# A Mamba layer's step widths by one Softplus pass on ScalarE instead of three passes and a maximum on VectorE

### Which function is being tuned?

```python
def scan(u, delta, A, Bm):                        # 16 states per channel
    def step(h, inp):
        u_t, d_t, b_t = inp
        dA = jnp.exp(d_t[..., None] * A)          # decay
        h = h * dA + (u_t * d_t)[..., None] * b_t[:, None, :]
        return (h, h.sum(-1))
    ...
xn = layernorm(layernorm(x), ln_gamma, ln_beta)
u, z = jnp.split(xn @ in_proj_w, 2, axis=-1)
u = silu(causal_conv4(u, conv_w) + conv_b)
Bm = (u @ x_proj_w)[..., 16:]
delta = softplus(u @ dt_proj_w + dt_proj_b)       # the step widths
y = (scan(u, delta, -exp(A_log), Bm) + u * D_param) * silu(z)
s = y @ out_proj_w + layernorm(x)
g = silu(tanh(layernorm(x) @ weight @ aux_weight1 @ aux_weight2 + bias))
out = s * g                                       # x is (8, 4096, 1024)
```

### What does the change do?

The step widths are made by one ScalarE pass per half, Softplus with the bias `dt_proj_b`, from PSUM straight into `dl`. Relu, exponential and logarithm and their semaphores go, and so does VectorE's maximum. Both halves stand behind the decay of state 8 in nearly all pairs, one after the other; before, the six ScalarE passes stood between the decays of states 6 to 10, and the two maxima behind the scans of states 9 and 10. Many entries of other pieces in the step tables are moved by one or two states.

```diff
 STEP = {
-    "d": (4, 5), "rl": (6, 7), "ex": (7, 8), "ln": (8, 10), "dd": (9, 10),
-    "e": (10, 11), "eo": (11, 12), "m": (10, 11), "mo": (11, 12),
+    "d": (4, 5), "sf": (8, 8), "e": (10, 11), "eo": (11, 12), "m": (10, 11),
+    "mo": (11, 12), "u": (12, 12), "uo": (13, 14), "z": (14, 15),
...
-            def sp_relu(d, p):
-                filled(h, p, "d", d)
...
-                h.activation(sp[:, p, :], main[p], AF.Relu,
-                             bias=dtc[:, d % NJ:d % NJ + 1],
-                             scale=-1.0).then_inc(a_rl, 1)
-
-            def sp_exp(d, p):
-                h.wait_ge(a_rl, 2 * d + p + 1)
-                h.activation(sp[:, p, :], sp[:, p, :], AF.Exp,
-                             bias=cl(C_CL), scale=-1.0).then_inc(a_ex, 1)
-
-            def sp_ln(d, p):
-                h.wait_ge(a_ex, 2 * d + p + 1)
-                h.activation(sp[:, p, :], sp[:, p, :], AF.Ln,
-                             bias=cl(C_ONE)).then_inc(a_ln, 1)
+            def widths(d, p):
+                filled(h, p, "d", d)
+                if d >= 2:
+                    h.wait_ge(a_da, S * (d - 1))
+                    h.wait_ge(g_w, d - 1)
+                elif d == 0:
+                    h.wait_ge(d_fbs, 16)
+                h.activation(dl[:, d % 2, p * HT:(p + 1) * HT], main[p],
+                             AF.Softplus, bias=prmv(P_DTB + d % NJ)
+                             ).then_inc(e_b[p], 1)
...
                     for p in range(2):
-                        for r in due(q, s, "rl", p):
-                            sp_relu(r + 1, p)
-                        for r in due(q, s, "ex", p):
-                            sp_exp(r + 1, p)
-                        for r in due(q, s, "ln", p):
-                            sp_ln(r + 1, p)
+                        for r in due(q, s, "sf", p):
+                            widths(r + 1, p)
```

More of the change, by code:

```diff
@@ L21 @@
 EPS = 1e-5
-CLAMP = 20.0
 P_CB, P_DTB, P_GAM, P_BET, P_D = 0, 16, 32, 40, 48
-C_ONE, C_CL, C_RT = 0, 1, 2
+C_RT = 0
 W1 = NK * 128
@@ L28 @@
 STEP = {
[5 rows of a table removed]
[4 rows of a table added]
 NEXT = {
     "z": (4, 4), "zo": (5, 6), "e": (5, 6), "eo": (6, 7), "d": (6, 7),
[3 rows of a table removed]
[2 rows of a table added]
 LAST = {
     "u": (-2, -1), "uo": (0, 0), "v": (0, 0), "vs": (1,), "x": (3,),
[3 rows of a table removed]
+    "xo": (5,), "d": (6, 7), "sf": (8, 8), "e": (14, 15), "eo": (13, 14),
+    "m": (12, 13), "mo": (14, 15)}
 MORE = [
[14 rows of a table removed]
-MNEXT = [
[13 rows of a table removed]
-MLAST = [
[15 rows of a table removed]
[12 rows of a table added]
+MNEXT = [
[10 rows of a table added]
+MLAST = [
[12 rows of a table added]
 EARLY = (1, 2, 3, 4, 6, 7, 8, 9, 11, 12, 13, 14)
@@ L132, in has @@
         return NQ - NJ < q < NQ
-    if key in ("d", "rl", "ex", "ln", "dd"):
+    if key in ("d", "sf"):
         return 0 <= q < NQ - 1
@@ L323, in build_program @@
         prm = sb("prm", [128, 64], F32)
-        cells = sb("cells", [128, 4], F32)
+        cells = sb("cells", [128, 2], F32)
         cw = sb("cw", [128, 4 * NJ], F32)
@@ L328, in build_program @@
         cwl = sb("cwl", [128, 4 * NJ], F32)
-        dtc = sb("dtc", [128, NJ], F32)
         gam = sb("gam", [128, NK], F32)
@@ L365, in prmv @@
             return prm[:, i:i + 1]
-        def cl(i):
-            return cells[:, i:i + 1]
         bank = [psf[:, i * HT:(i + 1) * HT] for i in range(8)]
@@ L463, in build_program @@
         d_tl = d_br
-        a_rl, a_ex, a_ln = sem("a_rl"), sem("a_ex"), sem("a_ln")
         g_w, g_b, a_da, v_h, a_hs = (sem(n) for n in (
@@ L967, in _ @@
         def _(h):
-            h.memset(cl(C_ONE), 1.0)
-            h.memset(cl(C_CL), CLAMP)
             h.memset(cells[:, C_RT:C_RT + 2], -0.5)
@@ L1065, in _ @@
                 v_xp, 1)
-            h.tensor_scalar(dtc[:], prm[:, P_DTB:P_DTB + NJ], -1.0, CLAMP,
-                            ALU.mult, ALU.add).then_inc(v_xp, 1)
             for i in range(NJ):
@@ L1098, in _ @@
                         last.then_inc(v_fb, 1)
[L1100 to L1110, removed]
             def gate(q):
@@ L1125, in apply @@
                 return h.tensor_tensor(g, src, g, ALU.mult)
-            for p in range(2):
-                delta(0, p)
             for q in range(NQ):
@@ L1150, in _ @@
                         gate(r)
-                    for p in range(2):
-                        for r in due(q, s, "dd", p):
-                            delta(r + 1, p)
                     for k in range(2):
@@ L1277, in v_copy @@
                 filled(h, p, "v", i)
-                read_out(h, p, "d", i - NJ + 1)
+                if i > 2 * NJ:
+                    h.wait_ge(a_v, i // NJ - 1)
                 h.activation(sp[:, p, :], main[p], AF.Copy).then_inc(
@@ L1335, in _ @@
             h.activation(an, an, AF.Exp).then_inc(a_c, 1)
[L1336 to L1341, removed]
+            for p in range(2):
+                widths(0, p)
             for p in range(2):
```

### What does the profiler show before the change?

The page is one execution under the profiler, slowest core; times in us unless marked ns, Lnnn a source line. Parts: engine busy times, 40 slices in busy tenths (PEclk is TensorE's granted clock), DMA queues, the critical chain, the costliest instruction groups (busy, mean ns, idle before and its releaser), DMA issues.

```text
span 2911.4 us, 37804 instructions; the slowest of 8 cores (2894.5 to 2911.4 us)
## 1 busy us (share of the span) xinstructions
PE 2315.2 (80%) x10048; PEld 949.8 (33%) x10048; DVE 2636.6 (91%) x1584; ACT 2071.1 (71%) x2703; POOL 2452.1 (84%) x846
## 2 busy tenths in 40 slices
PE   5876878777877788787887888888678788788879
PEld 3442333333332333333332333333223333333324
DVE  6858999999979999999979999999889999999992
ACT  5767777778767777777767777777666776676661
POOL 5769999998869888888868888888778898899882
PEclk9998999999998999999988999999888999999989
DMA  8776333344234322322133222221125432443345
GB/s 229 219 209 161 82 88 81 83 94 94 58 88 145 84 80 73 96 61 69 59 108 132 80 80 80 73 64 65 61 97 184 154 116 86 139 130 95 111 130 190
DMA packets 164981, 314.93 MB, mean 108 GB/s; under 512 B 77455, under 2 KB 79887, under 8 KB 163096
## 3 DMA queue, kind: packets, MB, share of 16 engines
q1 hardware_dynamic: 162776, 286.04, 31.0%
q0 software_dynamic: 2000, 26.48, 5.6%
HBM read 261.74 MB, written 101.59 MB: 125 GB/s over the span
## 4 chain that ended last, share of the span: by engine, by line
DVE 30%; PE 27%; issue 18%; ACT 17%; POOL 4%; DMA 3%; DVEq 1%; SPq 0%; ACTq 0%; POOLq 0%
DVE hb L1144 25%; PE psf L1517 9%; ACT psf L1365 8%; PE psf L1586 6%; POOL pbf L1875 4%; PE psf L1572 3%; PE psf L1621 2%; DVE dl L1107 2%; PE psf L1645 2%; ACT L1365 2%; PE psf L1536 2%; DVE yb L1120 2%; ACT uc L1271 1%; ACT zr L1250 1%; ACT sp L1315 1%
## 5 line engine op out<-in xcount | busy, mean ns | idle before, releaser
L1875 POOL TENSOR_TENSOR pbf<-wu,brep 128x2048 bf16<-128x2048 bf16 x511 | 2073.0, 4068 | 249.5 <-DVE hb L1144 233.3
L1144 DVE TENSOR_TENSOR_SCAN hb<-psf,hst,pbf 128x1024 bf16<-128x1024 f32 x768 | 1746.4, 2331 | 83.3 <-ACT psf L1365 80.4
L1365 ACT ACTIVATE psf<-dl,aneg 128x1024 f32<-128x1024 f32 x1024 | 1133.6, 1113 | 403.7 <-DVE hb L1144 397.6
L1586 PE MATMUL psf<-hb,idb 128*128 128x512 bf16 x2048 | 586.0, 417 | 356.7 <-DVE hb L1144 355.6
L1572 PE MATMUL psf<-uc,wdt 128*128 128x512 bf16 x2032 | 506.4, 412 | 146.7 <-ACT uc L1271 98.2
L1144 DVE TENSOR_TENSOR_SCAN hb<-psf,pbf 128x1024 bf16<-128x1024 f32 x256 | 567.2, 2270 | 51.7 <-ACT psf L1365 34.6
L1586 PEld LDWEIGHTS psf<-hb,idb 128*128 128x128 bf16 x2048 | 186.5, 104 | 716.4 <-issue 605.3
L1517 PE MATMUL psf<-xh,win 128*128 128x512 bf16 x1536 | 365.4, 387 | 7.1 <-ACT uc L1271 7.1
L1572 PEld LDWEIGHTS psf<-uc,wdt 128*128 128x128 bf16 x2032 | 208.5, 104 | 438.6 <-issue 245.9
L1536 PE MATMUL psf<-upre,cdg 128*128 128x512 bf16 x1024 | 232.4, 379 | 0.0
L1517 PEld LDWEIGHTS psf<-xh,win 128*128 128x128 bf16 x1536 | 152.1, 99 | 199.5 <-issue 34.5
(11 more groups left out here) (121 smaller groups left out, 1851.9 us busy)
## 6 DMA issues: line engine op xcount, KB each, us to landing
wdt<-wdt_sp SPq DMA_DIRECT2D x64, 512.0 KB, 4.3
win<-win_sp SPq DMA_DIRECT2D x48, 512.0 KB, 3.5
lnx<-x_tm SPq DMA_DIRECT2D x38, 512.0 KB, 4.6
brep<-b_sp SPq DMA_DIRECT2D x32, 512.0 KB, 7.0
yb_sp<-yb SPq DMA_DIRECT2D x63, 256.0 KB, 3.5
out_tm<-lnx SPq DMA_DIRECT2D x26, 512.0 KB, 5.7
cdg<-cd_sp SPq DMA_DIRECT2D x48, 256.0 KB, 3.0
sz_sp<-zr SPq DMA_DIRECT2D x48, 256.0 KB, 2.8
```

The source lines that it names most:

```text
L1144: h.tensor_tensor_scan(hb[:, m % 8, :], decays(m), pbf[:, m // 2 % 3, s % 2, :], 0.0 if c == 0 else hst[:, j, s:s + 1], ALU.mult, ALU.add) ...
L1365: h.activation(decays(m), dl[:, q % 2, :], AF.Exp, scale=aneg[:, q % NJ, s:s + 1]).then_inc(a_da, 1)
L1586: x = h.matmul(yps[:, p * HT:(p + 1) * HT], idb[:], hb[:, m % 8, p * HT:(p + 1) * HT], start=(s == 0), stop=False)
L1875: h.tensor_tensor(pbf[:, m // 2 % 3], wu[:, q % 2, None, :].broadcast_to([128, 2, TS]), brep[:, 2 * k:2 * k + 2, :], ALU.mult).then_inc(g_ ...
```

### What were the times without the change?

| what | value |
|---|---|
| time, median of 3 runs (lowest to highest) | 2913.92 us (2911.39 to 2947.67) |
| profiled execution | 2912.9 us, span of the slowest core 2911.4 us |
| VectorE (DVE) busy | 2636.6 us, 91% |
| GpSimd (POOL) busy | 2452.1 us, 84% |
| TensorE (PE) busy | 2315.2 us, 80% |
| ScalarE (ACT) busy | 2071.1 us, 71% |
| scans waiting for a decay (DVE hb L1144 <- ACT psf L1365) | 115.0 us in 80 waits |
| chain that ended last | VectorE 30%, TensorE 27%, issue 18%, ScalarE 17% |

### What was expected?

The prediction took VectorE to bound the stretch that the change touches. From 2913.9 us it took 92.9 us for the maxima and added 20 us for the ScalarE lump, giving 2841 us, range 2815 to 2890.

### What happened to the run time?

The kernel now needs 1.3% less time.

The changed kernel takes 2876.64 us (median of 5 runs) against 2913.92 us before: ratio 0.9874, 95% interval 0.9838 to 0.9911. It is 37 us faster, where 73 us had been forecast. One run of the change took 2975.26 us with four of its cores at a lower granted clock; the ratio leaves such runs of both kernels out.

A forecast was written before the change was run, and what follows sets the result against it.

The forecast's parts named there:

- VectorE bounds the stretch: In the stretch changed, VectorE is the limit: busy 2636.6 of 2911.4 us, waiting only 115.0 us for ScalarE's decays.
- 92.9 us leave VectorE's queue: The 128 maxima leave VectorE's in-order queue, and their 92.9 us should leave the kernel's time.
- ScalarE's sum hardly moves, and the work comes in a lump of two loads and two passes: ScalarE loses 267.8 us, gains 90 us of passes and 164 us of loads, in lumps of 4.0 us without a decay.
- The lump "fits or misses by a few tenths", 20 us: ScalarE's lump and decay 9 end near 1016.0, scan 9 starts about 1015.8; charged 0.3 us a block, 20 us.
- Earlier release of the banks "can only help TensorE": The halves are read out of PSUM earlier, which can only help TensorE; no size given.
- more than 2% faster: The outcome class for the whole kernel given the most weight, chance 0.66.
- The way to slower: Lump doesn't fit (late second half or dearer Softplus): scans stall 158 us, time about 2979 us; slower by over 2%: 0.07.

### Why was the prediction half right?

**The main cause.** The change is 37 us faster because it takes 80 us out of VectorE's queue, and only 37 because some 36 us come back as scans that wait for decays (115.0 us before, 151.0 after). The main part of that is one thing: the load of the exponential's table behind Softplus starts only when the next decay's own wait, for scan 7, has ended. In the pair looked at it starts at 999.18 after 0.77 us of idling, and the scan of state 9 begins 0.42 us late. Before, that scan never waited; after, it waits like this in 58 of 63 pairs, 25.8 us together. In three other pairs the same scan waits 21.2 us together because the projected half that Softplus reads comes late, but earlier waits in these pairs are gone, and VectorE's idle time in them grew only from 25.7 to 32.6 us. With the table loaded early, by a tiny exponential that waits for nothing, one of the short waits is left and the kernel takes 2849.7 us, 27 us less, at a ratio of 0.9761 to the kernel before.

**VectorE bounds the stretch: right.** With the maxima put back on VectorE, and Softplus left where it is, the kernel took 2984.8 us, 108 us more than the change; VectorE was busy 87.0 us more and waited 20.8 us more for decays. That run gives the release of the PSUM banks back to VectorE too, but VectorE's waits for TensorE did not grow with it (58.2 us against 63.4).

**92.9 us leave VectorE's queue: right in kind, 13 us too large.** The sum took 92.9 us, 128 maxima at a mean of 726 ns, as what leaves the queue. Busy time, which counts overlapping instructions once, fell by 79.8 us. A maximum and the scan behind it overlap, so a maximum holds the next scan up for 0.64 us, and 128 x 0.64 = 82 us.

**ScalarE's sum hardly moves, and the work comes in a lump of two loads and two passes: right.** ScalarE is busy 2078.5 us after 2071.1. The two passes take 1.26 us, each load 1.28 us.

**The lump "fits or misses by a few tenths", 20 us: this step failed, by its reason more than by its first size.** It laid load, passes, load and decay end to end from the end of decay 8, and so let the second load run as soon as Softplus was over. The load waited. Seen from scan 7's end, 1.28 us of load and 1.12 us of decay must fit into the 2.26 us of scan 8, and they don't: scan 9 waits in 61 of 63 pairs. The estimate of 0.3 us a pair came near the 0.42 us of the pair looked at by luck: decay 8 ends there at 995.84, and end to end the lump and decay 9 would have been over at about 1000.8 (an estimate from the measured 1.28, 1.26, 1.28 and 1.12 us), 0.5 us before scan 8 ends at 1001.34. Decays cost 36 us more in all, not 20.

The Trainium skill ("ScalarE: Activation LUTs", in "Step-by-step: what each stage is for") says that the compiler puts the load right before the activation that needs it. The trace agrees: the load stands at 999.18, directly ahead of the decay at 1000.48, and the wait stands ahead of both.

**Earlier release of the banks "can only help TensorE": not shown.** VectorE's waits for TensorE ahead of the gate rose from 11.0 to 19.8 us. With the old step entries they were 10.9 us, so the rise comes with the other step entries that the change reset, not with Softplus.

**The reset step entries got no term.** With all entries but those of Softplus as before, the kernel took 2893.7 us: the reset entries are worth 17 us by the medians, 11 by the ratios. Without them the time would have stood at the upper end of the given range, 2890 us, so that it lies well inside is in part luck.

**The outcome.** The sum of 2841 us gave most weight to more than 2% faster; it came out at 1.3%. The terms by measurement are -80 for the maxima, +36 for the decays, and +7 for the rest. The way to slower, a stall of 2.5 us in each of 63 pairs, came in three pairs only, for one of its two reasons: the second half of the projection comes late there (ScalarE waits 7.82 us for it in one, and the scan behind stalls for 6 to 8 us in each). What stays open is where all of the last 12 us lie: with the exponential in place of Softplus, so without any extra load, the kernel took 2837.4 us, 12 less than with the table loaded early; about 6 of them lie in the three long waits.

### What carries over to other kernels?

In this kernel a table load inherited the place in the queue of the activation behind it, its wait included. Where a lump of another function stands before an activation that waits for a buffer, ask for the old table at once with a tiny activation that waits for nothing; here 0.20 us of ScalarE bought 0.42 us of the bounding engine per pair. Where a lump reads what another engine makes, look at every pair for the latest arrival: ScalarE's queue held all later decays behind a projected half that came 7.8 us late. Price what leaves an engine's queue by the distance between its neighbours' starts, not by the mean duration.

### What did the runs show of the hardware that was not expected?

- A table load waits with the activation that it serves: 42.3 us of idle time ahead of the exponential's loads, in 57 waits, ended with a scan of VectorE, and with an activation that waits for nothing in front, the load started right behind Softplus (at 989.40, behind passes that started at 988.12 and took 1.27 us).
- On VectorE a maximum of 0.73 us between two scans costs 0.64 us, because the scan behind it starts before the maximum's recorded end.
